# Blocks of 256 rows in place of 512 in a sorted expert stage

**Profiler page.** How to read it: one execution, slowest core, us unless ns; L and a number is a source line. 1 busy time by engine, 2 the same in 40 slices (tenths; PEclk the granted TensorE clock), 3 DMA queues, 4 the chain that set the end, 5 groups by cost and what they waited for, 6 DMA issues and landing times.

```text
span 1463.0 us, 61995 instructions
## 1 busy us (share of the span) xinstructions
PE 1229.9 (84%) x24796; PEld 859.9 (59%) x24796; DVE 839.8 (57%) x3768; ACT 683.4 (47%) x1911; POOL 851.5 (58%) x1222
## 2 busy tenths in 40 slices
PE   3898898888998888898898897079998999899982
PEld 2677676676777666676776676045544444444441
DVE  2776676667767757677676775234444444444441
ACT  3444344344444434344344331057666666666661
POOL 1255455555565545555554555227777777777777
PEclk9989889989999979999899986589999999999997
DMA  3222222222222212221221211354444444444430
GB/s 68 48 52 53 46 58 49 50 54 52 59 51 58 51 45 50 51 58 49 51 59 47 55 41 24 118 151 125 126 125 116 129 117 130 121 125 123 124 97 1
DMA packets 100016, 110.09 MB, mean 75 GB/s; under 512 B 21952, under 2 KB 71783, under 8 KB 99728
## 3 DMA queue, kind: packets, MB, share of 16 engines
q1 hardware_dynamic: 79760, 88.45, 22.6%
q0 software_dynamic: 19968, 17.66, 4.6%
HBM read 67.48 MB, written 25.39 MB: 63 GB/s over the span
## 4 chain that ended last, share of the span: by engine, by line
PE 47%; issue 21%; POOL 16%; DVE 11%; SPq 3%; DMA 1%; ACT 0%; POOLq 0%; DVEq 0%
POOL out L532 15%; PE score_ps L1019 9%; PE score_ps L1115 5%; PE front_ps L1071 5%; DVE probs L769 4%; PE qkv_ps L1055 4%; PE qkv_ps L1061 3%; DVE sent L791 3%; PE front_ps L986 3%; PE qkv_ps L995 3%; PE score_ps L1029 2%; PE score_ps L1104 2%; PE score_ps L1123 2%; PE qkv_ps L1048 2%; PE qkv_ps L999 2%
## 5 line engine op out<-in xcount | busy, mean ns | idle before, releaser
L532 POOL DMA_INDIRECT out<-result,rows x368 | 369.7, 1005 | 161.8 <-issue 114.2
L505 POOL DMA_INDIRECT scratch<-sent,dest x256 | 258.6, 1010 | 73.6 <-issue 63.8
L490 POOL TENSOR_TENSOR rstd<-var,minus_half 128x4 f32<-128x4 f32 x64 | 66.5, 1039 | 310.4 <-DVE var L740 310.4
L664 ACT ACTIVATE hidden<-score_ps,weights 128x512 f32<-128x512 f32 x368 | 223.1, 688 | 50.3 <-PE score_ps L1180 50.3
L769 DVE TENSOR_TENSOR probs<-score_ps,decay_mask 128x512 f32<-128x512 f32 x256 | 159.2, 684 | 107.8 <-PE score_ps L1019 107.8
L595 ACT ACTIVATE heads_T<-score_ps 128x256 f32<-128x256 f32 x64 | 24.6, 384 | 369.8 <-PE score_ps L1115 369.8
L1180 PE MATMUL score_ps<-x_T,weights 64*128 64x256 f32 x1472 | 185.8, 392 | 0.0
L1192 PE MATMUL qkv_ps<-hidden,weights 128*64 128x512 f32 x736 | 178.2, 605 | 0.0
L1180 PEld LDWEIGHTS score_ps<-x_T,weights 64*128 64x128 f32 x1472 | 135.9, 188 | 29.0 <-issue 16.4
L924 DVE TENSOR_TENSOR scaled<-rows 128x256 f32<-128x256 f32 x92 | 39.1, 425 | 190.9 <-DMA rows<-scratch 190.9
L1115 PE MATMUL score_ps<-probs,v_pad 64*32 64x64 f32 x8192 | 130.3, 262 | 17.2 <-issue 16.2
(11 more groups left out here) (150 smaller groups left out, 2302.0 us busy)
## 6 DMA issues: line engine op xcount, KB each, us to landing
weights<-in_bucket_weights SPq DMA_DIRECT2D x92, 388.0 KB, 3.5
xin<-in_x SPq DMA_DIRECT2D x128, 128.0 KB, 2.8
qk_heads<-qk_T SPq DMA_DIRECT2D x256, 64.0 KB
rows<-scratch SPq DMA_DIRECT2D x92, 140.0 KB, 2.2
out<-result,rows POOLq DMA_INDIRECT x368
scratch<-sent,dest POOLq DMA_INDIRECT x256
scratch<-padding_sb SPq DMA_DIRECT2D x29, 140.0 KB, 2.0
padding_sb<-in_padding SPq DMA_DIRECT2D x1, 140.0 KB, 2.2
```

What stands on the lines that cost most here:

```text
L505: gp.indirect_dma_start(out=scratch[:, :], out_offset=bass.IndirectOffsetOnAxis(ap=dest[two(y)][:, b:b + 1], axis=0), in_=sent[y.slot][:, ...
L532: gp.indirect_dma_start(out=out.rearrange("b t c -> (b t) c"), out_offset=bass.IndirectOffsetOnAxis(ap=ids, axis=0), in_=result[two(k)][:, ...
L664: sc.activation(hidden[two(k)][n][:, :].rearrange("p (q i t) -> p i q t", q=2, i=2), up_ps[:, 2 * (n // 2):2 * (n // 2) + 2, 2 * P * (n % ...
```

**Starting point.**

| quantity | value |
|---|---|
| median of 3 runs (lowest to highest) | 1461.92 us (1454.35 to 1463.97) |
| profiled execution | 1464.75 us, span 1463.0 us, mean granted clock 0.914 |
| busy over the span: PE, DVE, ACT, POOL | 84%, 57%, 47%, 58% |
| first stage, 0 to 900 us: busy PE, POOL | 775.88 us, 461.67 us |
| second stage, 1000 to 1400 us: busy PE, DVE, ACT, POOL | 366.75, 174.54, 259.20, 304.81 us |
| DMA share in 1000 to 1200 us, and in 1200 to 1400 us | 44%, 43% |
| longest entry of the chain of work that ended last | POOL, the indirect store (line 532), 15% of the span |

**Computes.**

```python
gate_logits = xf @ Wg + bg
top_w, top_i = jax.lax.top_k(gate_logits, 2)
top_w = jax.nn.softmax(top_w, axis=-1)
w_dense = jnp.sum(jax.nn.one_hot(top_i, E) * top_w[..., None], axis=1)
out = 0
for e in range(8):
    h = gelu(xf @ W1[e] + b1[e])              # 64 -> 256
    out = out + w_dense[:, e:e+1] * (h @ W2[e] + b2[e])   # 256 -> 64
h = h + out                                    # xf is layernorm(h)
```

**Modification.** A block holds 256 rows (two tiles of 128) in place of 512 (four). The number of blocks that suffices becomes 155. There are more than 128 blocks, so the table, which holds one block on each partition, is made in two halves, with ten more VectorE steps. Each block still loads the weights of its pair (388 KB). All operations on rows have half the columns; the number of matrix multiplications of the up and the down projection in a block stays the same, and the transposes and the indirect stores in a block are halved. The buffer counts (8 and 2) stay.

```diff
-BLOCKS = 92
-assert BLOCKS >= (ROWS + NB * (GT - 1)) // GT
+BLOCK_TILES = 2
+BLOCK = BLOCK_TILES * CHUNK
+BLOCKS = (ROWS + NB * (BLOCK - 1)) // BLOCK
+assert BLOCKS <= 2 * P
...
-        rows = [sb(f"rows{s}", [P, TILES, ROW]) for s in range(SLOTS)]
+        rows = [sb(f"rows{s}", [P, BLOCK_TILES, ROW]) for s in range(SLOTS)]
...
+        STORED = 16 * BLOCK_TILES
...
-                    sp.wait_ge(stored[two(k)], k.back(SLOTS).nth(2, SENT))
+                    sp.wait_ge(stored[two(k)], k.back(SLOTS).nth(2, STORED))
                 sp.dma_start(rows[k.slot][:, :, :].rearrange("p b k -> p (b k)"),
-                             scratch[bass.ds(row, GT), :].rearrange("(p b) k -> p (b k)", b=TILES))\
+                             scratch[bass.ds(row, BLOCK), :].rearrange("(p b) k -> p (b k)", b=BLOCK_TILES))\
                     .then_inc(rows_loaded[k.slot], 16)
...
-                for b in range(TILES):
+                for b in range(BLOCK_TILES):
                     ids = rows[k.slot][:, b, ID_AT:ID_AT + 1].bitcast(U32)
                     gp.indirect_dma_start(
...
-                    sc.activation(hidden[two(k)][n][:, :].rearrange("p (q i t) -> p i q t", q=2, i=2),
-                                  up_ps[:, 2 * (n // 2):2 * (n // 2) + 2, 2 * P * (n % 2):2 * P * (n % 2 + 1)]
-                                  .rearrange("p i (q t) -> p i q t", q=2), ACT.Gelu,
+                    sc.activation(hidden[two(k)][n][:, :].rearrange("p (i t) -> p i t", i=2),
+                                  up_ps[:, 2 * (n // 2):2 * (n // 2) + 2, P * (n % 2):P * (n % 2 + 1)], ACT.Gelu,
...
+            for half in range(2):
+                number = block_number_sb[:, half:half + 1]
+                then(ve.tensor_scalar(passed[:, :], running[n][:, :], number, None, ALU.is_le))
...
-                for q in range(2):
-                    last = te.transpose(x_ps[:, P * q:P * (q + 1)],
-                                        normed[two(k)][:, 2 * q:2 * q + 2, :].rearrange("p b c -> p (b c)"), ident[:, :])
-                last.then_inc(x_turned, 1)
+                te.transpose(x_ps, normed[two(k)][:, :, :].rearrange("p b c -> p (b c)"), ident[:, :])\
+                    .then_inc(x_turned, 1)
...
-                            part, cols = slice(C * i, C * (i + 1)), slice(2 * P * (n % 2), 2 * P * (n % 2 + 1))
+                            part, cols = slice(C * i, C * (i + 1)), slice(P * (n % 2), P * (n % 2 + 1))
...
-                for b in range(TILES):
+                for b in range(BLOCK_TILES):
                     last = te.transpose(token_ps[:, P * b:P * (b + 1)], y_T[two(k)][:, P * b:P * (b + 1)],
```

More of the change, by code:

```diff
@@ L146, in build_tower @@
         ones_bf = sb("ones_bf", [P, P], BF16)
-        block_number_sb = sb("block_number_sb", [P, 1])
+        block_number_sb = sb("block_number_sb", [P, 2])
         token_rows_sb = sb("token_rows_sb", [P, PER, TILES], U32)
@@ L212, in build_tower @@
         region_row = sb("region_row", [P, 1])
-        table = sb("table", [P, 2])
-        block_table = sb("block_table", [1, 2 * P], I32)
+        table = sb("table", [P, 4])
+        block_table = sb("block_table", [1, 4 * P], I32)
         padding_sb = sb("padding_sb", [P, TILES * ROW])
-        rows = [sb(f"rows{s}", [P, TILES, ROW]) for s in range(SLOTS)]
+        rows = [sb(f"rows{s}", [P, BLOCK_TILES, ROW]) for s in range(SLOTS)]
         weights = [sb(f"weights{s}", [P, WEIGHTS]) for s in range(SLOTS)]
[L220 to L227, removed]
+        scaled = sb("scaled", [P, BLOCK_TILES, C])
+        normed = [sb(f"normed{s}", [P, BLOCK_TILES, C]) for s in range(2)]
+        x_T = [sb(f"x_T{s}", [P, P]) for s in range(2)]
+        hidden = [[sb(f"hidden{s}{n}", [P, BLOCK]) for n in range(4)] for s in range(2)]
+        y_T = [sb(f"y_T{s}", [P, BLOCK]) for s in range(2)]
+        weighted = [sb(f"weighted{s}", [P, BLOCK_TILES, 2, C]) for s in range(2)]
+        both = [sb(f"both{s}", [P, BLOCK_TILES, C]) for s in range(2)]
+        result = [sb(f"result{s}", [P, BLOCK_TILES, C]) for s in range(2)]
         def banks(name, n):
@@ L245, in build_tower @@
         up_ps = score_ps
-        down_ps, x_ps, token_ps = qkv_ps[:, 0, :], qkv_ps[:, 1, 0:2 * P], front_ps[:, 0, :]
+        down_ps, x_ps, token_ps = qkv_ps[:, 0, 0:BLOCK], qkv_ps[:, 1, 0:P], front_ps[:, 0, 0:BLOCK]
         loaded_first = sem("loaded_first")
@@ L323, in build_tower @@
         SETUP_V = 6
-        TABLE_STEPS = 25
+        TABLE_STEPS = 35
         block = ctx.enter_context(nc.Block())
@@ L417, in load_block @@
                 bucket = sp.value_load(block_table[0:1, bass.ds(k.number, 1)], min_val=0, max_val=NB - 1)
-                row = sp.value_load(block_table[0:1, bass.ds(P + k.number, 1)], min_val=0, max_val=NO_BUCKET)
+                row = sp.value_load(block_table[0:1, bass.ds(2 * P + k.number, 1)], min_val=0, max_val=NO_BUCKET)
                 if k.back(SLOTS).exists:
-                    sp.wait_ge(stored[two(k)], k.back(SLOTS).nth(2, SENT))
+                    sp.wait_ge(stored[two(k)], k.back(SLOTS).nth(2, STORED))
                 sp.dma_start(rows[k.slot][:, :, :].rearrange("p b k -> p (b k)"),
-                             scratch[bass.ds(row, GT), :].rearrange("(p b) k -> p (b k)", b=TILES))\
+                             scratch[bass.ds(row, BLOCK), :].rearrange("(p b) k -> p (b k)", b=BLOCK_TILES))\
                     .then_inc(rows_loaded[k.slot], 16)
@@ L435, in _ @@
             for s in range(2):
-                sp.wait_ge(stored[s], SENT * BLOCKS // 2)
+                sp.wait_ge(stored[s], STORED * ((BLOCKS + 1 - s) // 2))
         @block.gpsimd
@@ L895, in _ @@
             then(ve.tensor_tensor(bucket_count[:, :], rank_ps[:, 0, 0:NB], bucket_start_sb[:, 0, :], ALU.subtract))
-            then(ve.tensor_scalar(padded_count[:, :], bucket_count[:, :], float(GT - 1), None, ALU.add))
-            then(ve.tensor_scalar(whole_blocks[:, :], padded_count[:, :], GT.bit_length() - 1, None,
+            then(ve.tensor_scalar(padded_count[:, :], bucket_count[:, :], float(BLOCK - 1), None, ALU.add))
+            then(ve.tensor_scalar(whole_blocks[:, :], padded_count[:, :], BLOCK.bit_length() - 1, None,
                                   ALU.logical_shift_right))
@@ L905, in _ @@
                 n, by = 1 - n, 2 * by
[L906 to L915, removed]
+            for half in range(2):
+                number = block_number_sb[:, half:half + 1]
+                then(ve.tensor_scalar(passed[:, :], running[n][:, :], number, None, ALU.is_le))
+                then(ve.tensor_tensor(passed_blocks[:, :], passed[:, :], bucket_blocks[:, :], ALU.mult))
+                then(ve.tensor_reduce(block_bucket[:, :], passed[:, :], AXIS.X, ALU.add))
+                then(ve.tensor_reduce(first_block[:, :], passed_blocks[:, :], AXIS.X, ALU.add))
+                then(ve.tensor_scalar(has_rows[:, :], block_bucket[:, :], float(NB), None, ALU.is_lt))
+                then(ve.tensor_tensor(in_bucket[:, :], number, first_block[:, :], ALU.subtract))
+                then(ve.tensor_tensor(in_bucket[:, :], in_bucket[:, :], has_rows[:, :], ALU.mult))
+                then(ve.tensor_scalar(region_row[:, :], block_bucket[:, :], float(REGION), None, ALU.mult))
+                then(ve.scalar_tensor_tensor(table[:, 2 + half:3 + half], in_bucket[:, :], float(BLOCK), region_row[:, :], ALU.mult, ALU.add))
+                then(ve.tensor_scalar(table[:, half:half + 1], block_bucket[:, :], float(NB - 1), None, ALU.min))
@@ L916, in _ @@
             dve.wait_ge(table_turned, 1)
-            ve.tensor_copy(block_table[:, :], front_ps[0:1, 0, 0:2 * P]).then_inc(table_done, 1)
+            ve.tensor_copy(block_table[:, :], front_ps[0:1, 0, 0:4 * P]).then_inc(table_done, 1)
             def norm(k):
@@ L922, in norm @@
                     dve.wait_ge(normed_done, k.back(1).count(1))
-                of = lambda at: rows[k.slot][:, :, at:at + 1].to_broadcast([P, TILES, C])
+                of = lambda at: rows[k.slot][:, :, at:at + 1].to_broadcast([P, BLOCK_TILES, C])
                 ve.tensor_tensor(scaled[:, :, :], rows[k.slot][:, :, H_AT:H_AT + C], of(R_AT), ALU.mult)\
@@ L935, in weigh @@
                 ve.tensor_tensor(weighted[two(k)][:, :, :, :],
-                                 token_ps.rearrange("p (b e c) -> p b e c", b=TILES, e=2),
-                                 rows[k.slot][:, :, W_AT:W_AT + 2].unsqueeze(3).to_broadcast([P, TILES, 2, C]),
+                                 token_ps.rearrange("p (b e c) -> p b e c", b=BLOCK_TILES, e=2),
+                                 rows[k.slot][:, :, W_AT:W_AT + 2].unsqueeze(3).to_broadcast([P, BLOCK_TILES, 2, C]),
                                  ALU.mult).then_inc(weighted_done, 1)
@@ L945, in weigh @@
                 if k.back(2).exists:
-                    dve.wait_ge(stored[two(k)], k.back(2).nth(2, SENT))
+                    dve.wait_ge(stored[two(k)], k.back(2).nth(2, STORED))
```

(4 more changed lines are left out.)

**After the run.** Slower: a run takes 2.5% more time than it did.

The kernel with blocks of 256 rows took 1502.46 us in the median of 10 runs, against 1461.8 us for the kernel before, 40.7 us more. The ratio is 1.0252, with a 95% interval of 1.0215 to 1.0289: it is slower. The profiled execution has a span of 1505.8 us, against 1463.0 us.

What follows compares the result with a forecast made beforehand. The buffer loop, 3.1 us a block at most, was to bound the second stage; at 3.05 us taken, 155 blocks cost 473 us, 7 less, and pipeline filling saved 6: 1462 - 13 = 1449 us, range 1405 to 1500 us.

Steps and rivals of the forecast that it cites:

- GpSimd's stores: Second stage: indirect stores pace it at 5.2 us a block before; two a block take 2.6 us, 405 us for 155 blocks.
- The loop: Second stage: a load waits for the store eight blocks before; three blocks take 9.3 us at most, 3.1 us a block.
- TensorE's 2.8 us a block: Second stage: up projection 1.25 us in place of 2.0, down projection and turns halved; together estimated 2.8 us a block.
- The longer table: Made while SyncE still sends padding, before the second stage's loads; claimed to cost nothing.
- The first stage: The part of the kernel before the block loads; claimed not to change.
- the sum of the loop: Second stage, three blocks: stores 2.3, landing up to 2.97, load 2.2 and VectorE 1.8 us, 9.3 us at most.
- two stores, the landing of the last: Second stage: two GpSimd stores of a block, 2.3 us, then the store's landing, up to 2.97 us.
- load of the rows: Second stage: a block's rows come 2.2 us after their load is issued, as in the kernel before.
- VectorE, norm to result: Second stage: five VectorE operations on half the columns, estimated at 1.8 us.
- My 2.97 us: Second stage: upper figure for a store's landing, read from the last store's end to the span's end.
- The other side I had named: Second stage: 63 more weight loads crowd transfers, 3.35 us a block, 1495 us; chance of slower by over 1% was 0.31.

**Why the prediction was wrong.**

I had forecast 1449 us, slightly faster than before, with 3.05 us for a block in the second stage. The kernel took 1502.46 us, and a block 3.39 us. For 155 blocks the difference of 0.34 us is 53 us, as much as the whole miss.

**The main cause of the slowdown, shown by runs:** with blocks half as large, the same 8 load buffers and 2 result buffers hold half as many rows, and the stage stopped being paced by GpSimd's stores (5.26 us for a block of 512 rows) and became paced by a loop through the buffers: a store lands (its end is signalled), the load that waits for its buffer is issued, the rows land, VectorE norms them ahead of an older block's result, and that result is stored. The loop is three blocks long and took 10.3 us. The weight loads lengthen the transfers in it: with their bytes left out, the landings in the chain of waits fell from 3.95 to 2.90 us in the mean, and the loads of rows from 2.94 to 2.47 us. With 16 load buffers and 4 result buffers, all weight loads kept, the kernel took 1402.57 us, 100 us less and 4.1% below the kernel before; with the buffers as they were and the weight bytes left out it took 1442.8 us; and with both changes it took 1407.07 us, no less than with the buffers alone. So in this kernel the traffic costs time only where a loop waits for a single transfer.

**What was right.** GpSimd's stores no longer set the pace, as I had said: they fell by 63 us of busy time. The loop was the right one, seen in advance: it was the longest limit I named. TensorE's 2.8 us a block was right too: once the loops had buffers enough, it set a pace of 2.73 us. The longer table cost nothing, since it was ready at 935.5 us, while the first load of a block was issued at 959.58 us, behind the padding. The first stage didn't change: 775.83 us of TensorE work in its first 900 us, against 775.88 us.

**The step that failed** is the sum of the loop. I had added up two stores, a landing, a load and VectorE's work to 9.3 us at most for three blocks, and took 3.05 us a block. Beside it stands one turn of the loop, of 10.28 us, in the trace of the kernel after:

| term | forecast | trace |
|---|---|---|
| two stores, the landing of the last, SyncE's start of the load (0.16 us in the trace) | 2.3 + 2.97 = 5.27 us | 1.28 + 3.56 = 4.84 us |
| load of the rows | 2.2 us | 3.04 us |
| VectorE, norm to result | 1.8 us | 1.61 us |
| from VectorE's result to GpSimd's first store | not counted | 0.79 us |
| sum for three blocks | 9.3 us | 10.28 us |

Two terms did it, and two that I had put too high gave back part of it. I took the load of the rows from the kernel before, 2.2 us, though the change itself sends more weight loads beside it: in the chain of waits from 1000 to 1400 us the 28 loads took 2.94 us in the mean. And I left out the 0.79 us from the end of a result to the start of its first store, which the kernel before hides, because there GpSimd hardly ever waits for the result (5 times from 1000 to 1400 us, 1.5 us in all).

The landing came out by luck. My 2.97 us, from the end of the last store, was read at the very end of the kernel before; from that store's start it is 3.95 us. The 76 landings that SyncE waited for in that kernel from 1000 to 1400 us took 2.24 us in the mean and 2.85 us at most; in the chain of the kernel after, 31 landings took 3.95 us in the mean (2.75 to 5.51 us). So the landing grew by 1.7 us, and a figure taken too high for the kernel before covered it. I had called 9.3 us an upper bound while load and landing had no bound at all.

In some turns SyncE adds a step. In 69 of the 118 loads from 1000 to 1400 us it waited for a landing; else a load could go out only after SyncE had issued the weight load before it and read the block's numbers, 2.19 us after the load before (at 1211.79 and 1213.98 us in the trace). Such a turn takes in a fourth block: that one took 13.51 us, 3.38 us a block, so the step didn't change the pace.

**The other side I had named**, that the weight loads crowd the transfers, load and landing each take 0.5 us more, the block takes 3.35 us and the kernel 1495 us, is what happened. By its own terms (1 us over three blocks) it should have read 3.38 us and some 1500 us. That the block came so close, 3.39 us, is in part luck: over the kernel before the load grew by 0.7 us and the landing by 1.7 us, and the 0.79 us was not in it, while the landing had been put too high from the start. It had too small a chance: that the loop would be the pace was already in the forecast, and every crowding goes straight into the pace then.

**A loop I had not counted.** Behind the first one stands a second, through the 2 result buffers: the store two blocks before must land before a result is written. It takes 6.4 us for two blocks, so 3.2 us a block. It was hidden behind the longer one: in 400 us of the kernel after VectorE's result waited only 22.4 us for a landing, and 178.3 us once VectorE weighed before it normed. Opening the first loop alone, by 16 load buffers or by VectorE weighing before it norms, gave 1483.99 and 1474.92 us, not the 1415 to 1440 us I expected; opening the second alone, by 4 result buffers, gave 1497.13 us.

**What to carry to other kernels.**

When a block gets smaller and the number of buffers stays, count each loop that closes over a buffer in blocks and in microseconds: the transfers in it hardly shrink with the block or even grow (here the load took 2.2 us in the kernel before and 2.94 us in the chain of the kernel after, the landing 2.24 and 3.95 us), so a loop that was free at 5.3 us a block set the time where the engines needed 2.73 us. Price the transfers in it beside the traffic of the kernel after, not of the kernel before, and add the starts of engines that never had to wait. When opening one loop brings less than it should, look at the chain again before giving up the theory: here two loops lay 0.2 us a block apart, opening one brought 28 us at most, and opening both 100 us, which turned a slower kernel into a faster one.

**What the runs showed of the hardware.**

How long the load of a block's rows (70 KB) took went with how closely it followed the weight load of the block before. In the kernel after, from 1000 to 1400 us, timed by the end of VectorE's wait, the 80 loads that were issued more than 2.4 us after the load before took 1.9 us in the median, and the 38 that came closer 3.0 us. With 4 result buffers and nothing else changed it was 1.9 us (71 loads) and 3.2 us (45); with the weight bytes left out, at 47 GB/s and a DMA share of 0.20, it was 1.9 us for both kinds (106 and 29). So at one mean traffic, 155 to 159 GB/s and a share of 0.55 to 0.57 in the kernel after, a load took the one or the other. The view's median of 2.9 us for that kernel is of the 15 loads whose landing the trace records; over all 118 it is 2.3 us. The Trainium skill, on its page "DMA: Bandwidth & Descriptors", section "Latency and other measured facts", states that the latency of device memory is 0.2 us on average and 2 us at high load. The traces agree with the direction, by 1.1 us between the two kinds of load in the kernel after; no run here shows whether the memory or the queueing in the DMA engines adds it.

TensorE's granted clock from 1000 to 1200 us was 1.00, its upper level of 2.4 GHz, in the kernel before and in the one with 16 load and 4 result buffers. In the kernel after it was 0.99 there and 0.97 from 1200 to 1400 us: some work ran at the lower level of 1.2 GHz. One such stretch went from 986.49 to 993.32 us; before it TensorE had sat idle for 1.76 us, up to 984.93 us, and then worked for 1.6 us at the upper level. The 16 instructions of the up projection at 986.54 us took 2.08 us in place of the 1.16 us they usually take. In the first stage, with the same TensorE work, the granted clock lay between 0.89 and 0.92 over 0 to 900 us, and that stage's end moved by up to 23 us between profiled executions; so the second stages of two kernels are better compared from their own start than by the span.
